# The first tile of x in one transfer of whole rows, and VectorE's parameter work ahead of its statistics

**Profiler page.** One profiled execution on the slowest core, in us unless ns is written; L12 is line 12 of the kernel. 1 busy time (PEld: TensorE's weight loads), 2 busy tenths in 40 slices (PEclk: granted clock), 3 DMA queues, 4 the chain that ended last, 5 costly groups with the idle time before them and its releaser, 6 DMA issues.

```text
span 111.2 us, 1751 instructions
## 1 busy us (share of the span) xinstructions
PE 104.6 (94%) x658; PEld 59.4 (53%) x658; DVE 79.9 (72%) x132; ACT 53.1 (48%) x50; POOL 56.2 (51%) x69
## 2 busy tenths in 40 slices
PE   2997979999899999999999999999999999999990
PEld 2997855444456446446446444464464464544660
DVE  0635759658999889793535628889979999999221
ACT  4004698979594781999997000425443030030000
POOL 3233544821675105988999990222079999100000
PEclk9999999999999999999999999999999999999999
DMA  3899999999999999600042244000000310040441
GB/s 98 206 314 421 423 407 412 407 414 405 411 411 407 411 405 407 261 21 3 0 189 87 108 189 189 0 0 3 0 0 6 133 56 0 0 189 0 189 147 50
DMA packets 6489, 21.62 MB, mean 194 GB/s; under 512 B 848, under 2 KB 1104, under 8 KB 6480
## 3 DMA queue, kind: packets, MB, share of 16 engines
q1 hardware_dynamic: 6336, 21.50, 49.8%
q10 hardware_dynamic: 144, 0.00, 0.1%
HBM read 17.31 MB, written 4.19 MB: 193 GB/s over the span
## 4 chain that ended last, share of the span: by engine, by line
PE 78%; DMA 9%; DVE 5%; SPq 2%; issue 2%; POOL 2%; ACT 1%; DVEq 0%
PE spare_bank L733 25%; PE ffn_bank L733 19%; DMA y<-x 9%; PE att_bank L716 6%; PE yT_bank L716 5%; PE yT_bank L707 5%; PE ffn_bank L716 5%; PE ffn_bank L778 5%; PE spare_bank L716 3%; PE yT_bank L778 2%; PE att_bank L707 2%; DVE x_stats L465 1%; DVE y L504 1%; PE att_bank L698 1%; SPq L212 1%
## 5 line engine op out<-in xcount | busy, mean ns | idle before, releaser
L316 POOL TENSOR_TENSOR y<-y,bias_g 128x1024 f32<-128x1024 f32 x8 | 21.7, 2724 | 0.2 <-DVE y L537 0.2
L383 ACT ACTIVATE ctx_u<-ctx_raw,par,inv 128x1024 uint8<-128x1024 f32 x15 | 18.3, 1236 | 1.8 <-DMA ctx_raw<-ctx_kv 1.7
L404 ACT ACTIVATE norm<-y,y_beta,y_alpha 128x1024 f32<-128x1024 f32 (+1 forms) x9 | 10.2, 1146 | 15.0 <-POOL y_beta L295 12.8
L303 POOL TENSOR_SCALAR ctx_q<-ctx_u,nzero 128x1024 bf16<-128x1024 uint8 x12 | 13.4, 1125 | 6.5 <-DVE ctx_u L493 3.3
L733 PE MATMUL spare_bank<-w,n_hi 128*128 128x512 f16 x64 | 14.6, 379 | 0.0
L733 PE MATMUL spare_bank<-w,n_lo 128*128 128x512 f16 x64 | 14.6, 379 | 0.0
L561 DVE SCALAR_TENSOR_TENSOR w_differs<-w,w_raw 128x1024 uint8<-128x1024 f16 x8 | 14.2, 1788 | 0.0
L292 POOL TENSOR_TENSOR y_alpha<-y_var,neg_half 128x1 f32<-128x1 f32 x8 | 4.4, 550 | 18.7 <-DVE y_var L508 18.7
L465 DVE BATCH_NORM_STATS2 x_stats<-y 128x6 f32<-128x512 f32 x16 | 10.3, 684 | 4.8 <-DMA y<-x 4.8
L716 PE MATMUL att_bank<-ctx_q,aT 128*128 128x512 bf16 x48 | 12.1, 379 | 1.0 <-POOL ctx_q L303 1.0
L514 DVE BATCH_NORM_STATS2 y_stats<-y 128x6 f32<-128x512 f32 x16 | 10.3, 685 | 1.0
(11 more groups left out here) (79 smaller groups left out, 157.0 us busy)
## 6 DMA issues: line engine op xcount, KB each, us to landing
ctx_raw<-ctx_kv SPq DMA_DIRECT2D x16, 512.0 KB, 14.4
w_raw<-w_t SPq DMA_DIRECT2D x8, 512.0 KB, 15.3
y<-x SPq DMA_DIRECT2D x7, 512.0 KB, 15.5
out<-y SPq DMA_DIRECT2D x7, 512.0 KB, 2.6
y<-x SPq DMA_DIRECT2D x2, 256.0 KB, 3.0
bias_g<-bias SPq DMA_DIRECT2D x1, 512.0 KB, 16.8
out<-y SPq DMA_DIRECT2D x1, 256.0 KB, 2.0
out<-y SPq DMA_DIRECT2D x2, 128.0 KB, 1.9
```

Of the source, the lines that this page charges most:

```text
L303: nc.gpsimd.tensor_scalar(ctx_q[:, k, :], ctx_u8[:, k, :], nzero2[:, :], 1.0, ALU.add, ALU.mult).then_inc(ctx_q_pool, 1)
L316: nc.gpsimd.tensor_tensor(y[:, t, :], y[:, t, :], bias_g[:, :], ALU.add).then_inc(y_bias_ready, 1)
L383: nc.scalar.activation(ctx_u8[:, k, :], ctx_raw[:, k, :], ACT.Identity, bias=zero2, scale=inv2[:, :]).then_inc(ctx_u8_ready, 1)
L404: nc.scalar.activation(norm[:, t % 2, cols], y[:, t, cols], ACT.Identity, bias=y_beta[:, t:t + 1], scale=y_alpha[:, t:t + 1]).then_inc(nor ...
```

**Old kernel.**

| | before |
|---|---|
| median of 3 runs | 112.76 us |
| the profiled execution's own time | 113.02 us |
| its span in the profile | 111.2 us |
| TensorE matmul busy | 104.6 us (94%) |
| VectorE busy | 79.9 us (72%) |
| GpSimd busy | 56.2 us (51%) |
| ScalarE busy | 53.1 us (48%) |
| chain that ended last | PE 78%, DMA 9%, DVE 5% |
| granted TensorE clock | full in all slices |

**Reference program.**

```python
def fake_quant(x, scale, zp):
    q = jnp.clip(jnp.round(x / scale + zp), 0.0, 255.0)
    return (q - zp) * scale

x = x + tanh(g_xattn) * matmul(fake_quant(layernorm(x), s1, z1), fake_quant(ctx_4096, s2, z2))
x = x + tanh(g_ffn) * (einsum('bsi,oi->bso', layernorm(x), weight * weight_scale) + bias)
```

**Change tried.** Tile 0 of x is loaded by one transfer of 128 rows of 4 KB, in place of two of 128 half rows of 2 KB with a semaphore each. VectorE's four small operations on the parameters, which stood between the statistics of the two halves of tile 0, stand ahead of both.

```diff
-        first_half_in = sem("first_half_in")
...
-            for h in range(NH):
-                sp.dma_start(y[:, 0, half(h)], x_rows[0][:, half(h)]).then_inc(first_half_in if h == 0 else x_in[0], 16)
+            load_x(0)
             load_ctx(0, 0)
             load_x(1)
...
             def x_half_statistics(t, h):
-                if t == 0 and h == 0:
-                    dve.wait_ge(first_half_in, 16)
-                else:
-                    dve.wait_ge(x_in[t], 16)
+                dve.wait_ge(x_in[t], 16)
                 nc.vector.bn_stats(x_stats[:, t, h, :], y[:, t, half(h)]).then_inc(x_stats_ready, 1)
...
-            x_half_statistics(0, 0)
             dve.wait_ge(params_in, 16)
             nc.vector.tensor_tensor(scale1_sq[:, :], scale1, scale1, ALU.mult).then_inc(par_chain, 1)
             nc.vector.reciprocal(inv2[:, :], scale2).then_inc(quant_ready, 1)
             nc.vector.tensor_scalar(nzero2[:, :], zero2, -1.0, None, ALU.mult).then_inc(quant_ready, 1)
             nc.vector.tensor_scalar(nzero1[:, :], zero1, -1.0, None, ALU.mult).then_inc(quant_ready, 1)
+            x_half_statistics(0, 0)
             x_half_statistics(0, 1)
             x_moments(0)
             quantise_x(0)
```

**Estimate beforehand.** The prediction took loads to bound the kernel where the change acts, and TensorE from 16.7 us on. Its terms summed to 112.76 - 0.2, or about 112.55 us, with a range of 111.9 to 113.2 us.

**Effect.** Run time went down by 0.78%.

The changed kernel takes 111.94 us (median of 8 runs, 111.69 to 112.20) against 112.72 us (112.33 to 113.26) for the kernel before: a ratio of 0.9922, with a 95% interval of 0.9903 to 0.9941. It is 0.8 us, or 0.8%, faster. Run once more among the experiments it took 112.28 us beside 112.76 us for the kernel before, ratio 0.9936 (0.9913 to 0.9958); the gain by the medians is 0.5 us there.

A forecast was written before the change was run, and what follows sets the result against it.

The forecast's parts named there:

- Loads bound the kernel there, through x of tile 2: Start of kernel: waits run through tile 2's x, landed at 12.9 us, to the dense TensorE stretch from 16.7 us.
- An issue saved is worth at most 0.42 us, and less, since an earlier issue mostly waits longer: SyncE's first issues: one of 0.42 us goes; gain at most 0.42 us, expected less as loads were already at rate.
- What is left is fewer, longer rows, 0.1 to 0.3 us: Loads at the start: fewer, longer rows for one of some six transfers, estimated to gain 0.1 to 0.3 us.
- Tile 0 gets later by 0.2 to 0.6 us, and slack takes it in: VectorE's tile 0 statistics: quantised tile 0 comes 0.2 to 0.6 us later; 1.0 us slack before TensorE's transpose, no cost.
- Slower if the undivided transfer lands after 4.9 us: Tile 0's x load: landing after about 4.9 us slips later work up to 1.2 us, to 113.96 us; slower by over 1% 0.10.

The follow-up runs named there:

- the one far above its median: The changed kernel with SyncE waiting for GpSimd's identity matrix before ctx block 0, so later loads are issued later: 112.26 us, ratio 0.9947; its profiled execution took 113.75 us.

**Why the prediction was wrong.**

The prediction was 112.55 us and no difference that matters; measured were 111.94 us against 112.72 us, ratio 0.9922 (0.9903 to 0.9941). The time is just inside the range given (111.9 to 113.2 us), but the kernel is clearly faster, by 0.78 us where 0.2 us had been forecast.

**The main cause.** With tile 0's x in one transfer in place of two, the loads behind it come up to the full rate sooner: 4.87 MB had arrived by 15 us, against 4.52 and 4.66 MB in two traces of the kernel before. The last ctx block that the first attention needs lands at 21.07 us in place of 21.82 us, and the first attention result follows at 23.83 us in place of 24.58 us. That the load does it and not VectorE's order is shown by the two parts put in alone: the whole-row transfer alone took 112.37 us, ratio 0.9945 (0.9906 to 0.9984), VectorE's order alone 112.77 us, ratio 1.0006 (0.9977 to 1.0036).

What it is about the single transfer is shown only in part. The best supported answer is that there is one transfer less at the head of SyncE's queue. The changed kernel with one more transfer of only 3.5 KB behind tile 0's x took 112.68 us, ratio 0.9987 (0.9967 to 1.0008): the gain was gone by the ratio, while by the medians 0.3 us of it was left (113.00 us for the kernel before beside it). Its one profiled execution had the first attention result at 23.86 us, as early as the changed kernel. The time of the issues is no large part: with all later loads issued 0.3 to 0.4 us later the changed kernel took 112.26 us beside its own 112.28 us. What in the queue makes a transfer cost anything there is not shown.

Point by point:

- *Loads bound the kernel there, through x of tile 2.* Right for the kernel before. The prediction did not look at what came next: the last ctx block bound the kernel exactly as much (landing 21.82 us plus 2.76 us, the same 24.58 us as tile 2's landing 12.91 us plus 11.67 us).
- *An issue saved is worth at most 0.42 us, and less, since an earlier issue mostly waits longer.* As far as it speaks of issue time, it held: issuing the later loads 0.3 to 0.4 us later cost the changed kernel nothing that could be seen. As a bound on the gain it failed, for 0.78 us came.
- *What is left is fewer, longer rows, 0.1 to 0.3 us.* This is the step that failed: the term was too small, as the whole gain was 0.78 us, and 0.5 us by the medians when both kernels were run again. It took the transfer to cost its issue and its bytes. The prediction quoted the 306 to 348 GB/s from 2 us on, but those are two slices only. The rows on the rate behind them had the hint: 139 to 205 GB/s from 3.5 to 5.5 us, a third to a half of the later rate, with the DMA engines busy 60% of the time or more. That stretch was read as a queue busy with a fixed number of bytes, and not as a loss that could shrink. In the changed kernel it ends about 1 us sooner and is never below 229 GB/s.
- *Tile 0 gets later by 0.2 to 0.6 us, and slack takes it in.* The size was off, the mechanism right. The parameters landed at 4.6 us, not 3.7 us, and VectorE had been put behind them; tile 0 was 1.0 us later (quantised at 8.57 us, not 7.57). It used up the slack in front of TensorE's transpose, which began at 8.63 us, 0.06 us later than before. In a second trace of the kernel before the transpose began at 7.76 us, so the slack that the prediction counted on is not always there. It cost nothing even so: the first attention product waits for ctx block 0 as well, and began at 10.73 us in the changed kernel, against 11.33 and 11.24 us in the two traces of before.
- *Slower if the undivided transfer lands after 4.9 us.* It landed at 4.40 us, and the second half before at 4.43 us (4.19 us in a second trace). The bytes arrive about as late in one piece as in two. Something near to that rival was seen in another run: with the second half issued from ScalarE it landed at 6.97 us, and the kernel took 113.32 us, ratio 1.0063 (1.0034 to 1.0091). The loads behind tile 0 were as early there as in the change (the last ctx block at 21.12 us), although tile 0 came in 2 KB half rows.

**Where the rest went.** x of tile 2 lands 2.17 us earlier (12.91 to 10.74 us), and only 0.75 us of it reaches the end. From tile 2's x to the last ctx block seven transfers follow: 8.91 and 8.92 us in the two traces of before, 1.27 us each, but 10.33 us in both traces of the change. At 17.2 us one of the 16 DMA engines takes up one packet of another kind; the DMA view of the changed kernel, 17.1 to 18.4 us:

```profile
q1 hardware_dynamic: 140, 0.51, 97.9%
q8 instruction: 1, 0.02, 5.3%
```

That is 5.3% of 16 engines' 1.3 us, or 1.1 us of one engine for a block of instructions. From there on the last engine to land is 2.6 us behind the first, where it had been 1.2 us. The kernel before has the same block at 18.3 us, but its slowest engine was already 3.0 us behind, and the block did not make it later. The Trainium skill, page "Runtime: NRT & Kernel Launch", section "Instruction fetch mechanics", says that an engine's instructions are refilled in blocks of 16 KiB over a DMA queue of their own; the trace agrees (one packet of 16,384 bytes). No run leaves the block out, but the other traces bear the reading out. Of ten (all but the one far above its median), seven show the lag of the last engine grow by 0.85 to 1.56 us with the first or second load to land behind the block. In the other three, two of the kernel before and the one with the tiny transfer, an engine was already 2.3 to 3.0 us behind, and the lag does not grow. Where the growth exceeds the 1.10 us of the block, as the 1.4 us here, the rest is not explained.

The transfer cut in 256 pieces of 1,984 bytes took 112.75 us, ratio 0.9969 (0.9948 to 0.9991), between the two kernels, so a part for the size of the pieces stays open. With two transfers of 64 whole rows the kernel took 112.97 us, ratio 1.0023 (0.9981 to 1.0065), as slow as before; but its issues were slow too, and x of tile 2 was issued 1.0 us later than in the change. The Trainium skill, page "DMA: Bandwidth & Descriptors", section "Rules for kernel authors", advises one transfer of 128 partitions over two for the two halves, as both run on the same 16 engines; this case agrees, with 1.0023 for the two halves and 0.9922 and 0.9936 for the one transfer.

**What to carry to other kernels.**

While loads are what the first products wait for, count the transfers at the head of the queue, and not only their bytes and issue time: here one more, of only 3.5 KB, cost 0.6 to 0.7 us by the ratios and 0.2 to 0.5 us by the medians. Before pricing an earlier landing, look for the second gate: work out from the trace when each later input would have bound the same work, since here the gate behind took away two thirds of what tile 2 had gained. A stretch in which a queue is busy at half its rate is a cost that a change can move, and a reason for a wider range.

**What the runs showed of the hardware.**

- A transfer is as late as the last of 16 engines, and a lag that an engine takes on at the start stays: x of tile 2 landed 1.15 us after its first engine in the change and 3.05 us before, and x of tile 3, 3.8 us later, with the same 1.17 and 3.04 us.
- One block of 16,384 bytes of instructions occupied one DMA engine for 1.10 us. Behind it, in the change, the lag of the last of 16 engines went from 1.17 to 2.56 us and stayed.
- How long SyncE needed for the first issues: 0.38 to 0.43 us for 128 rows of 4 or 2 KB, 0.59 and 0.57 us for 64 rows of 4 KB, 0.67 us for 256 pieces of 1,984 bytes. The issue right behind the last two, 128 rows of 4 KB, took 0.58 and 0.57 us as well, so the shape of the transfer itself does not settle it.
- When the 3.5 KB of parameters, issued by ScalarE at 0.73 us, arrive differs with what SyncE issues beside them: 3.66 to 3.76 us with two half-row transfers (three traces), 4.31 to 4.59 us with one whole-row transfer (three traces), 2.43 us with two of 64 rows and 2.33 us with one of 256 pieces (one trace each).
